# One-hot feature transform on TensorE with one gathered block: accumulating gathers replaced by slot additions on VectorE, and all early rounded weight parts made by ScalarE

## The chip, the cores and the metric

The kernel runs on all 8 cores of one Trainium2 chip. Each core does the same program on its own eighth of the batch and shares nothing with the others but the memory of the chip. The metric is the device time of one execution in microseconds (us), that of the slowest core; smaller is better.

## What is computed

A small evaluation network for 2048 positions. Each position has two sides (white, black) of 30 feature indices out of 4476. The reference makes a 0/1 vector of each side (an index that occurs twice still counts once), multiplies it by the transform weights, clips, and runs three small layers:

```
def transform(idx):
    feats = _one_hot_features(idx)          # zeros, .set(1.0) at the 30 indices
    return jnp.clip(feats @ ft_w.T, -1.0, 1.0)      # 4476 -> 512
h = jnp.concatenate([transform(white), transform(black)], axis=1)
h = jax.nn.relu(h @ w1.T + b1)   # 1024 -> 512
h = jax.nn.relu(h @ w2.T + b2)   # 512 -> 256
h = jax.nn.relu(h @ w3.T + b3)   # 256 -> 128
out = h @ wo.T + bo              # 128 -> 1
```

## The kernel before

A core has 256 positions times 2 sides, that is four blocks of 128 sides. Three blocks (BLOCKS, numbered 0 to 2) go through TensorE; the fourth is gathered from memory.

**The three blocks.** VectorE compares the indices with tables of codes (L357): high_hot and low_hot are 0/1 rows for the upper and the lower seven bits of an index. It does so in 24 groups, two at a time after the first two. TensorE multiplies the two (count, L514, four small matmuls a group), and ScalarE turns each group of counts into 0/1 in multihot (place_multihot, L461). count(g) waits until ScalarE has placed group g-3 (a ring of three). Eight groups are one block. Then TensorE multiplies multihot by the transform's weights, 35 tiles of 128 rows and 512 columns, three blocks each (multiply, L519). float32 weights are split in two: high_part, the rounded value (made by ScalarE in make_high, L471, or by VectorE, L366), and low_part, what is left (make_low, L251, VectorE). Tiles are made in pairs. The high parts of the first tiles are multiplied while groups of blocks 1 and 2 are still being counted (meet_high), one tile between two counts; then come the low parts of tiles 0 to 11, then tile after tile.

**Rings.** stage holds 16 tiles (8 pairs) as loaded, high_part and low_part 12 tiles (6 pairs). SyncE issues the load of pair p (a chunk of 2 tiles, 0.5 MB) when low_part of pair p-8 is made; ScalarE makes high_part of pair p when TensorE is through with pair p-6. Pairs 0 to 16 and half of 17 are transform weights, the rest is w1.

**The gathered block.** GpSimd issues 30 indirect DMAs (L288), each of which brings one row of 512 floats for each of 128 sides: 0.26 MB. GATHER_PLAN says into which of the ten slots of sums each goes: gathers 0 to 9 fill the slots; 10 to 17 add onto slots 2 to 9 while they land (compute_op add); 18 to 29 overwrite slots of 2 to 9 once VectorE has added them away. add_slots(fill) (L389) adds a pair of slots onto slots 0 and 1; there are ten such fills, the last two and three of the others after the transform's low parts. Rows wanted are computed by VectorE in three pieces (mark); a repeated index is sent to a row of zeros. Between gathers 2 to 11 GpSimd writes a spacer (L307, 800 columns) that only takes time.

**VectorE's order is written out by hand**: comparisons, with the casts of pairs 1 and 4 among them (HIGH_AFTER, after groups 10 and 18); low parts of pairs 0 to 17, with add_slots ahead of some (ADDED_BEFORE); then add_slots(5), add_slots(6), clip(0), add_slots(7), clip(1), hidden0_low(0), low part of pair 18, hidden0_low(1), clip(2), add_slots(8), add_slots(9), the last addition and the clip of the gathered block. An instruction that waits holds up all that stand behind it.

**The end of TensorE's work.** The last five transform tiles are done block by block (end_tiles), block 0, then block 2, then block 1; turn(i) (L596) transposes a clipped block and so waits for clip(i). turn(0) stands ahead of the first tile of the last block, turn(1) behind that tile. Then come layer 1 (L602) with turn(2) and turn(3), and the small layers.

## Time and profile before

| | |
|---|---|
| median of 3 runs | 95.84 us (95.52 to 95.88) |
| the profiled execution | 95.57 us |
| span of its slowest core (core 3), first to last instruction | 93.8 us |
| spans of the eight cores | 91.9 to 93.8 us |
| TensorE busy | 87.1 us, 93% |
| VectorE / ScalarE / GpSimd busy | 69.5 / 41.9 / 52.4 us |
| read from memory | 20.18 MB, 215 GB/s over the span |

All rows below are of core 3 where nothing else is said, in us from its first instruction. 1.8 us of the profiled execution lie outside of the span. A timeline row has start, duration, engine, line, operation and tiles; what stands in brackets is the time for which the engine had been idle and what ended it.

### The profile page before, as it was taken

The numbers are of one execution on the slowest core, as the hardware profiler recorded it, in microseconds if no ns is written. First come the engines' busy times: TensorE is split into PE (matmuls) and PEld (weight loads), VectorE is DVE, ScalarE is ACT, GpSimd is POOL, SyncE is SP. The second block draws the span as 40 slices with busy tenths as digits, with TensorE's granted clock in tenths as the row PEclk, the third lists the DMA queues.
The fourth block names the chain that finished last, engine by engine and source line by source line (L and its number), as shares of the span: only waits on it lengthen the run. The fifth ranks groups of instructions, "written<-read, shape, count | busy, mean of one in ns | idle before, by whom it ended". The sixth has DMA issues, their size and how long they took to land.

```text
span 93.8 us, 1322 instructions; the slowest of 8 cores (91.9 to 93.8 us)
## 1 busy us (share of the span) xinstructions
PE 87.1 (93%) x475; PEld 68.7 (73%) x475; DVE 69.5 (74%) x96; ACT 41.9 (45%) x60; POOL 52.4 (56%) x47
## 2 busy tenths in 40 slices
PE   4999985999999999999999999999976999999981
PEld 1355753776777888888888888888844899999960
DVE  0389999999999919897491954595079899999520
ACT  2424978796891048724444424230002832206252
POOL 7447998999999888888887170448720000000000
PEclk9999999759999999999999999999999999999999
DMA  1989999999957899999999999999992450000000
GB/s 17 152 250 292 313 302 330 278 327 313 298 210 219 154 265 275 268 293 293 288 303 292 296 316 326 300 336 271 331 334 110 79 208 0 0 0 0 7 0 0
DMA packets 7216, 20.28 MB, mean 216 GB/s; under 512 B 1336, under 2 KB 1833, under 8 KB 7209
## 3 DMA queue, kind: packets, MB, share of 16 engines
q1 hardware_dynamic: 4027, 12.06, 41.2%
q0 software_dynamic: 2912, 7.87, 32.3%
q10 hardware_dynamic: 270, 0.26, 1.0%
q8 instruction: 4, 0.07, 0.3%
q14 instruction: 3, 0.02, 0.1%
HBM read 20.18 MB, written 0.00 MB: 215 GB/s over the span
## 4 chain that ended last, share of the span: by engine, by line
DMA 31%; POOL 30%; PE 20%; issue 8%; DVE 6%; ACTq 1%; ACT 1%; POOLq 0%; DVEq 0%
DMA sums<-feature_rows_dram,rows_wanted 27%; POOL sums L288 21%; PE banks L602 12%; POOL spacer L307 8%; DVE sums L389 4%; DMA codes<-codes_dram 4%; PE banks L676 2%; PE banks L519 2%; PE banks L596 2%; PE banks L667 1%; PE banks L686 1%; DVE clipped L410 1%; ACTq L455 1%; DVE high_hot L357 0%; PE banks L692 0%
## 5 line engine op out<-in xcount | busy, mean ns | idle before, releaser
L288 POOL DMA_INDIRECT sums<-feature_rows_dram,rows_wanted x29 | 40.9, 1410 | 14.0 <-DVE sums L389 6.6
L519 PE MATMUL banks<-high_part,multihot 128*128 128x512 f32 x105 | 34.7, 417 | 0.0
L519 PE MATMUL banks<-low_part,multihot 128*128 128x512 f32 x105 | 29.3, 389 | 0.0
L471 ACT ACTIVATE high_part<-stage 128x1024 fp32r<-128x1024 f32 (+1 forms) x20 | 20.5, 1038 | 19.5 <-PE banks L519 10.1
L251 DVE TENSOR_TENSOR low_part<-stage,high_part 128x1024 fp32r<-128x1024 f32 (+1 forms) x22 | 25.7, 1196 | 4.6 <-ACT high_part L471 4.1
L519 PEld LDWEIGHTS banks<-high_part,multihot 128*128 128x128 f32 x105 | 20.1, 194 | 4.0 <-ACT multihot L461 0.6
L519 PEld LDWEIGHTS banks<-low_part,multihot 128*128 128x128 f32 x105 | 19.7, 188 | 4.0
L389 DVE TENSOR_TENSOR sums<-sums 128x1024 f32<-128x1024 f32 x10 | 12.2, 1222 | 9.6 <-DMA sums<-feature_rows_dram,rows_wanted 9.5
L514 PE MATMUL banks<-high_hot,low_hot 120*128 120x140 f16 x96 | 16.4, 306 | 1.6 <-DVE low_hot L357 1.5
L461 ACT ACTIVATE multihot<-banks 128x560 fp32r<-128x560 f32 x24 | 14.6, 643 | 7.3 <-PE banks L514 6.8
L514 PEld LDWEIGHTS banks<-high_hot,low_hot 120*128 120x128 f16 x96 | 9.4, 123 | 7.6 <-DVE low_hot L357 4.1
L537 PE MATMUL banks<-zeros 128*128 128x512 f16 x21 | 8.5, 518 | 1.4 <-POOL zeros L293 1.4
L357 DVE TENSOR_TENSOR high_hot<-codes,high 120x1120 f16<-120x1120 f16 (+1 forms) x13 | 8.9, 688 | 0.0
L489 ACT ACTIVATE hidden_high<-banks 128x512 fp32r<-128x512 f32 x4 | 2.4, 599 | 14.3 <-PE banks L596 14.3
L357 DVE TENSOR_TENSOR low_hot<-codes,low 120x1024 f16<-120x1024 f16 (+1 forms) x13 | 8.3, 640 | 0.2 <-DMA codes<-codes_dram 0.2
L307 POOL MEMSET spacer<- 128x800 f16 x10 | 8.4, 842 | 0.0
L500 ACT ACTIVATE stage<-banks,bias 128x256 f32<-128x256 f32 (+1 forms) x8 | 3.2, 421 | 7.3 <-PE banks L602 4.5
L602 PE MATMUL banks<-hidden_high,high_part 128*128 128x256 f32 x32 | 5.6, 283 | 0.0
L602 PE MATMUL banks<-hidden_high,low_part 128*128 128x256 f32 x32 | 5.6, 282 | 0.0
L602 PE MATMUL banks<-hidden_low,high_part 128*128 128x256 f32 x32 | 5.5, 279 | 0.0
L537 PEld LDWEIGHTS banks<-zeros 128*128 128x128 f16 x21 | 2.6, 128 | 3.9 <-issue 2.2
L602 PEld LDWEIGHTS banks<-hidden_high,high_part 128*128 128x128 f32 x32 | 4.6, 188 | 0.1
(42 smaller groups left out, 49.3 us busy)
## 6 DMA issues: line engine op xcount, KB each, us to landing
stage<-weight_tiles_dram SPq DMA_DIRECT2D x21, 512.0 KB, 13.6
w_sb<-w_dram SPq DMA_DIRECT2D x1, 512.0 KB, 3.8
sums<-feature_rows_dram,rows_wanted POOLq DMA_INDIRECT x29, 10.5
stage<-weight_tiles_dram SPq DMA_DIRECT2D x1, 256.0 KB, 19.8
codes<-codes_dram ACTq DMA_DIRECT2D x1, 131.2 KB, 3.0
w_sb<-w_dram SPq DMA_DIRECT2D x1, 128.0 KB, 4.5
codes<-codes_dram ACTq DMA_DIRECT2D x1, 120.0 KB, 3.6
identity<-identity_dram SPq DMA_DIRECT2D x1, 64.0 KB
```

Source lines behind the costliest of these rows:

```text
L251: return engine.tensor_tensor(low_part[:, in_ring(pair, RING), :], stage[:, in_ring(pair, STAGE_RING), :], high_part[:, in_ring(pair, RING ...
L288: nc.gpsimd.indirect_dma_start(out=sums[:, slot, :], out_offset=None, in_=feature_rows, in_offset=bass.IndirectOffsetOnAxis(ap=rows[:, num ...
L307: nc.gpsimd.memset(spacer[:, :], 0.0).then_inc(spacer_steps, 1)
L357: last = nc.vector.tensor_tensor(hot[:, slots, :, :], table.unsqueeze(1).to_broadcast(shape), wanted[:, quads].rearrange("p (g q) -> p g q ...
L389: nc.vector.tensor_tensor(sums[:, 0:KEPT, :], sums[:, 0:KEPT, :], sums[:, slot:slot + 2, :], ALU.add).then_inc(slots_added, 1)
L461: nc.scalar.activation(multihot[:, :, g * GROUP_COLUMNS:(g + 1) * GROUP_COLUMNS].rearrange("p h (q b) -> p h q b", b=QUAD), count_ring[:, ...
L471: nc.scalar.activation(high_part[:, in_ring(pair, RING), :], stage[:, in_ring(pair, STAGE_RING), :], ACT.Copy).then_inc(high_made, 1)
L500: nc.scalar.activation(to, source, ACT.Relu, bias=bias[:, column:column + 1]).then_inc(layer_read, 1)
L514: last = nc.tensor.matmul(count_ring[:, g % COUNT_RING, q, 0:COUNTS], low_hot[:, g % HOT_RING, :, q], high_hot[:, g % HOT_RING, :, q], sta ...
L519: return nc.tensor.matmul(transform[:, b, :], multihot[:, tile, b * TILE:(b + 1) * TILE], part[:, tile % RING, :], start=tile == FIRST_ORD ...
L537: nc.tensor.matmul(transform[:, 0, :], zeros[:, 0:TILE], zeros[:, :], start=True, stop=True)
L602: last = nc.tensor.matmul(layer1[:, t, 0:ROWS], part[:, tile % RING, t * TILE:(t + 1) * TILE], hidden[:, side, m, :], stop=final, start=si ...
```

## The change

- The additions in the DMA are gone. Gathers 10 to 29 all overwrite, in turn, slots 2 to 9, each pair once VectorE has added away what it held. So there are 14 fills instead of ten. Of these 13 stand among the low parts: two ahead of pair 0, one each ahead of pairs 3, 7, 8, 9, 10, 11, 12, 14, 15, 16 and 17; the last one stands behind hidden0_low(0). clip(0) now stands right behind the low part of pair 17.
- VectorE makes no high part any more. ScalarE makes pairs 0 to 3 ahead of groups 4, 9, 12 and 18, and pairs 4 and 5 behind the last group.
- TensorE multiplies the high parts of tiles 0 to 5 among the counts (before: 0 to 7), then 6 and 7 for blocks 0 and 1, and waits for all groups ahead of block 2. Three warming matmuls (L537) between the first counts are gone: 18 instead of 21.
- The spacer is 400 columns wide instead of 800 and stands ahead of gathers 2 to 9 instead of 2 to 11.
- The load of low_codes is issued by SyncE, second in its queue, instead of by ScalarE.

```diff
-GATHER_PLAN += [(KEPT + slot, True) for slot in range(SLOTS)]
 GATHER_PLAN += [(KEPT + number % SLOTS, False) for number in range(ACTIVE - len(GATHER_PLAN))]
...
-HIGH_BEFORE = {4: 0, 9: 2, 13: 3, 20: 5}
-HIGH_AFTER = {10: 1, 18: 4}
-ADDED_BEFORE = {11: 1, 13: 1, 14: 1, 16: 1, 17: 1}
-FIRST_ORDER, SECOND_ORDER, THIRD_ORDER = [*range(8)], [8, 9], [10, 11]
+HIGH_BEFORE = {4: 0, 9: 1, 12: 2, 18: 3}
+ADDED_BEFORE = {0: 2, 3: 1, 7: 1, 8: 1, 9: 1, 10: 1, 11: 1, 12: 1, 14: 1, 15: 1, 16: 1, 17: 1}
+FIRST_TILES, SECOND_TILES, THIRD_TILES = range(6), range(6, 8), range(8, 12)
...
-TILES_BEFORE_COUNTS = [[1, 1, 1, 1, 1, 1, 1, 1], [1, 1, 2, 1, 1, 1, 1], []]
-WARMING = {0: 10, 2: 4}
+TILES_BEFORE_COUNTS = [[1, 1, 0, 1, 1, 0, 1, 1], [1, 1, 1, 0, 1, 1, 1]]
+WARMING = {0: 10, 1: 1, 2: 4, 4: 1, 6: 1, 8: 1}
...
-SPACED = range(2, 12)
+SPACED = range(2, 10)
...
-        spacer = sb("spacer", [TILE, 800], F16)
+        spacer = sb("spacer", [TILE, 400], F16)
...
             sp.dma_start(index[:, :], indices).then_inc(index_loaded, 16)
+            sp.dma_start(low_codes, code_table[:, COUNTS:COUNTS + TILE, :]).then_inc(low_codes_loaded, 16)
             sp.dma_start(listed[:, :], gather_indices).then_inc(listed_loaded, 16)
...
-                if g in HIGH_AFTER:
-                    pair = HIGH_AFTER[g]
-                    wait_loaded(dve, pair)
-                    nc.vector.tensor_copy(high_part[:, in_ring(pair, RING), :], stage[:, in_ring(pair, STAGE_RING), :])\
-                        .then_inc(high_made_dve, 1)
...
-            add_slots(5)
-            add_slots(6)
             clip(0)
-            add_slots(7)
+            make_low(EARLY_PAIRS - 1)
             clip(1)
             make_hidden0_low(0)
-            make_low(EARLY_PAIRS - 1)
+            add_slots(fill)
             make_hidden0_low(1)
-            clip(2)
-            add_slots(8)
-            add_slots(9)
             dve.wait_ge(slots_added, len(FILLS))
             nc.vector.tensor_tensor(sums[:, 0, :], sums[:, 0, :], sums[:, 1, :], ALU.add).then_inc(slots_added, 1)
+            clip(2)
...
             act.dma_start(high_codes, code_table[:, 0:COUNTS, :]).then_inc(high_codes_loaded, 16)
-            act.dma_start(low_codes, code_table[:, COUNTS:COUNTS + TILE, :]).then_inc(low_codes_loaded, 16)
...
-            for pair in range(FIRST_PAIRS, EARLY_PAIRS):
+            for pair in range(len(HIGH_BEFORE), EARLY_PAIRS):
                 make_high(pair)
...
-                for _ in range(WARMING.get(g, 1)):
+                for _ in range(WARMING.get(g, 0)):
...
-            meet_high(0, FIRST_ORDER)
-            meet_high(1, FIRST_ORDER)
-            meet_blocks(SECOND_ORDER, (0, 1))
-            meet_high(2, FIRST_ORDER)
-            meet_blocks(SECOND_ORDER, (2,))
-            meet_blocks(THIRD_ORDER, range(len(BLOCKS)))
+            meet_high(0, FIRST_TILES)
+            meet_high(1, FIRST_TILES)
+            meet_blocks(SECOND_TILES, (0, 1))
+            pe.wait_ge(multihot_ready, GROUPS)
+            meet_blocks(FIRST_TILES, (2,))
+            meet_blocks(SECOND_TILES, (2,))
+            meet_blocks(THIRD_TILES, range(len(BLOCKS)))
```

## Rows read from the trace of the kernel before

**Rows 1.** The profile's page, part 1: busy time, share of span, instructions.

```profile
PE 87.1 (93%) x475; PEld 68.7 (73%) x475; DVE 69.5 (74%) x96; ACT 41.9 (45%) x60; POOL 52.4 (56%) x47
```

**Rows 2.** Table of stretches; after the times: TensorE clock, DMA share, GB/s.

```profile
17.30:21.00 3.70, 3.70 (x20) 2.58 (x20) 3.70 (x6) 3.37 (x6) 3.38 (x5) 0.54 1.00 323
40.50:65.00 24.50, 24.50 (x110) 20.27 (x108) 16.16 (x14) 8.51 (x8) 15.44 (x13) 1.00 1.06 304
```

**Rows 3.** Timeline of TensorE, counting stage, to the start of the low parts.

```profile
15.97 0.68 PE L514 MATMUL banks<-high_hot,low_hot 120*128 120x140 f16 x4 [1.13 <-DVE low_hot L357]
...
17.51 0.71 PE L514 MATMUL banks<-high_hot,low_hot 120*128 120x140 f16 x4
...
18.54 0.71 PE L514 MATMUL banks<-high_hot,low_hot 120*128 120x140 f16 x4
...
27.14 0.69 PE L514 MATMUL banks<-high_hot,low_hot 120*128 120x140 f16 x4
27.57 4.96 PE L519 MATMUL banks<-high_part,multihot 128*128 128x512 f32 x20
32.36 8.32 PE L519 MATMUL banks<-low_part,multihot 128*128 128x512 f32 x36
```

**Rows 4.** Timeline of VectorE, counting stage and the first low parts.

```profile
13.04 1.64 DVE L366 CAST high_part<-stage 128x1024 fp32r<-128x1024 f32 x1
...
19.63 0.98 DVE L366 CAST high_part<-stage 128x1024 fp32r<-128x1024 f32 x1
...
26.11 6.90 DVE L251 TENSOR_TENSOR low_part<-stage,high_part 128x1024 fp32r<-128x1024 f32 x6
```

**Rows 5.** Timeline of ScalarE, counting stage.

```profile
10.23 1.05 ACT L471 ACTIVATE high_part<-stage 128x1024 fp32r<-128x1024 f32 x1
11.18 2.22 ACT L461 ACTIVATE multihot<-banks 128x560 fp32r<-128x560 f32 x4
...
26.33 2.22 ACT L461 ACTIVATE multihot<-banks 128x560 fp32r<-128x560 f32 x4
```

**Rows 6.** The same timeline of TensorE on core 1.

```profile
31.52 8.32 PE L519 MATMUL banks<-low_part,multihot 128*128 128x512 f32 x36
```

**Rows 7.** Timeline of TensorE around the turns of blocks.

```profile
67.04 0.39 PE L519 MATMUL banks<-low_part,multihot 128*128 128x512 f32 x1
...
70.54 0.66 PE L596 MATMUL banks<-identity,clipped 128*128 128x128 f32 x4 [0.85 <-DVE clipped L410]
...
72.27 0.66 PE L596 MATMUL banks<-identity,clipped 128*128 128x128 f32 x4 [0.60 <-DVE clipped L410]
```

**Rows 8.** Timeline of VectorE, middle: additions 3, 5, 6 and low parts 14, 15, 17.

```profile
52.83 2.35 DVE L251 TENSOR_TENSOR low_part<-stage,high_part 128x1024 fp32r<-128x1024 f32 x2
...
57.62 1.23 DVE L389 TENSOR_TENSOR sums<-sums 128x1024 f32<-128x1024 f32 x1 [2.43 <-DMA sums<-feature_rows_dram,rows_wanted]
...
62.27 1.22 DVE L251 TENSOR_TENSOR low_part<-stage,high_part 128x1024 fp32r<-128x1024 f32 x1
64.23 1.23 DVE L389 TENSOR_TENSOR sums<-sums 128x1024 f32<-128x1024 f32 x1 [0.74 <-DMA sums<-feature_rows_dram,rows_wanted]
68.66 1.22 DVE L389 TENSOR_TENSOR sums<-sums 128x1024 f32<-128x1024 f32 x1 [3.21 <-DMA sums<-feature_rows_dram,rows_wanted]
```

**Rows 9.** DMA queues from 41 to 54 us: packets, MB, share of 16 engines.

```profile
q1 hardware_dynamic: 701, 2.55, 54.0%
q0 software_dynamic: 700, 1.27, 53.3%
```

**Rows 10.** The same from 56 to 63 us.

```profile
q1 hardware_dynamic: 325, 1.18, 51.7%
q0 software_dynamic: 326, 1.06, 49.7%
```

**Rows 11.** Timeline of GpSimd: gathers 10 (adding) and 22 (overwriting).

```profile
26.21 2.59 POOL L288 DMA_INDIRECT sums<-feature_rows_dram,rows_wanted x1 [0.16 <-issue]
...
53.69 1.18 POOL L288 DMA_INDIRECT sums<-feature_rows_dram,rows_wanted x1 [1.98 <-DVE sums L389]
```

More of the change, by code:

```diff
@@ L201, in nnue_kernel @@
         high_made = sem("high_made")
-        high_made_dve = sem("high_made_dve")
         low_made = sem("low_made")
@@ L239, in wait_high @@
         def wait_high(engine, tile):
-            pair = tile // PAIR
-            by_dve = sum(other <= pair for other in HIGH_AFTER.values())
-            if pair in HIGH_AFTER.values():
-                engine.wait_ge(high_made_dve, by_dve)
-            else:
-                engine.wait_ge(high_made, pair - by_dve + 1)
+            engine.wait_ge(high_made, tile // PAIR + 1)
         def wait_loaded(engine, pair):
@@ L397, in _ @@
                 make_low(pair)
-            assert fill == 5
+            assert fill == len(FILLS) - 1
             def make_hidden0_low(i):
@@ L519, in multiply @@
                 return nc.tensor.matmul(transform[:, b, :], multihot[:, tile, b * TILE:(b + 1) * TILE],
-                                        part[:, tile % RING, :], start=tile == FIRST_ORDER[0] and part is high_part,
+                                        part[:, tile % RING, :], start=tile == FIRST_TILES[0] and part is high_part,
                                         stop=tile == HIGHS - 1 and part is low_part)
```

## The prediction

> **What bounds the kernel now.** I read the profile in this order: the page's busy times, the table of stretches, then the timelines of TensorE, VectorE and ScalarE side by side, the DMA queues, and GpSimd last. TensorE is busy for 93% of the span [rows 1] and has no gap from the start of the low parts at 32.36 to the turns; the stretch from 40.5 to 65 is 24.50 of 24.50 us busy [rows 2, 3]. So no edit can gain anything in that middle. It can only start it earlier, shorten the turns behind it, or break it by a part that comes late. Three things limit the rest.
>
> The counting stage is a chain of three engines. TensorE waits 1.13 us for a comparison at 15.97, because VectorE spent 1.64 us on the cast of pair 1 [rows 3, 4]. Soon after, its clock is at the lower level, 1.2 GHz, for most of 17.3 to 21.0 (0.54 of full on average) [rows 2], and a count with the matmul behind it takes 1.03 us (17.51 to 18.54) [rows 3]. ScalarE, which places the counts, finishes the last group only at 26.33 + 2.22 = 28.55 [rows 5].
>
> At the turns TensorE idles 0.85 and 0.60 us for clip(0) and clip(1) [rows 7]. The reason is VectorE's hand-written order: add_slots(6) stands ahead of clip(0), and gather 23 let it start only at 68.66 [rows 8].
>
> DMA is saturated under the whole middle (share 1.06) [rows 2]. TensorE doesn't notice, as the parts are made well ahead: the low part of pair 17 is made at 62.27 + 1.22 = 63.49 and used at 67.04 [rows 7, 8]. That is the cover to watch.
>
> **Part 1: counting.** The two casts go from VectorE (1.64 + 0.98 = 2.6 us [rows 4]), and the 1.13 us wait with them. ScalarE makes four high parts among the groups as before (pairs 0 to 3 for 0, 2, 3, 5), but it no longer runs out of counts. I add up its work from 11.18 on, after the high part of pair 0: groups 4 to 23 are 20 placements at 2.22 / 4 = 0.555 us, and pairs 1, 2, 3 cost 1.05 us each [rows 5]: 11.1 + 3.15 = 14.25, so 25.4 without any idle. I add 0.2 for group 8, whose comparison still comes last, and 0.5 for group 17, whose count stands on TensorE behind the wait for all 16 groups of block 0 and 1. That makes 26.1 instead of 28.55. Is TensorE slower than that? From group 10, which I put at 14.8 (15.97 less the wait), 14 counts at 27.57 - 27.14 = 0.43 and eleven matmuls at 0.24 (a twentieth of 32.36 - 27.57 = 4.79) to twice that are 8.7 to 11.3 us [rows 3], so 23.5 to 26.1: no later than ScalarE. VectorE, 2.6 us lighter, is ahead of both.
>
> Behind the last placement TensorE has 20 matmuls left (8 of block 2, 12 of tiles 8 to 11) at the same 4.79 us: 26.1 + 4.8 = 30.9 for the first low part, instead of 32.36. **Gain 1.5 us.** Core 1, whose clock stayed up, starts its low parts at 31.52 [rows 6], so 0.84 us of this core's lateness is its own late index and its clock; core 1 gains 0.6 at least. I bound the gain by 0.1 (the lower clock comes again and costs four steps of 1.03 less 0.43 + 0.24 us, 1.4 us, none of it hidden) and 2.5 (all that ScalarE gains). I take 1.5, from the chain that ends last.
>
> High parts 4 and 5 are moved behind group 23 on ScalarE: ready at 27.2 and 28.2; TensorE wants them after 8 and 14 of its 20 matmuls, 28.0 and 29.5. They are hidden, with 0.8 us to spare. Removed warming matmuls and the shorter memset of the spacer cost nothing by themselves; the first risks the clock (rival B). low_codes moves on SyncE ahead of listed and of all loads of stage, which slip by one issue, under 0.6 us. ScalarE's first use of stage is at 10.23 behind four placements [rows 5], and nothing waits.
>
> **Part 2: additions and low parts.** VectorE gets 14 additions of 1.22 us instead of ten [rows 8]. Two now stand before the low part of pair 0: 2.4 us, the 2.6 us of the casts. So that part is made about when it was (26.11 + 1.15 [rows 4]), TensorE wants it at 30.9, and the loads of pairs 8 and on start as before. From pair 7 on, an addition and a low part cost 2 x 1.15 = 2.3 us (6.90 / 6 each, pipelined [rows 4]) against TensorE's 8.32 / 6 = 1.39 us a pair in the first low pass, in which pairs 0 to 5 are already made, and 2.72 us a pair (24.5 us for nine [rows 2]) later. VectorE keeps up if the DMA does.
>
> Does it? Before the low part of pair 17, chunks 8 to 17 (10 x 0.524 MB) and gathers 10 to 27 (18 x 0.262 MB) must land, 9.96 MB, from 27.5 on. While gathers added, queue 0 moved 1.27 MB in 700 packets for 53% of the engines' time; when they overwrite, 1.06 MB in 326 packets for 50% in little more than half the time [rows 9, 10]. So an adding gather has packets of half the size at the same price. The two queues get equal packet counts in both views, thus plain gathers get half of the bytes, not a third. At 2.24 MB in 7 us, 0.32 MB/us [rows 10], 9.96 MB are 31.1 us, to 58.6; I add 2 us for the gap until the first loads run. Then high part 1.05, addition and low part 2.4: ready at 64.1. TensorE wants it at 67.04 - 1.5 = 65.5. **Cost 0, cover 1.4 us**; at the rate under adding gathers (3.82 MB in 13 us, 0.294 [rows 9]) it is 2.8 us later, a stall of 1.4. That is the far bound; I take none, since gathers 18 to 21 landed at such a pace (additions 3 and 5 both waited for theirs, 57.62 to 64.23, four gathers in 6.6 us, 1.65 each [rows 8]).
>
> The Trainium skill speaks of this sharing: DMA: Bandwidth & Descriptors, section Queues, rings and completion order, says that each engine takes queues in turn, packet by packet; by that rule, the trace agrees (700 to 701, 326 to 325).
>
> **Part 3: the turns.** clip(0) now stands behind the low part of pair 17, not behind additions 5 and 6: it is ready when the block is. clip(1) stands behind the low part of pair 18 alone. Both waits go: 0.85 + 0.60 [rows 7]. **Gain 1.45 us.** What is late next? Addition 13 stands ahead of hidden0_low(1), which layer 1 wants about 4 us after turn(0); gathers 28 and 29 are issued after addition 9, which stands ahead of low part 14 (52.83 before [rows 8]), and should be down by 66, while it stands behind turn(0), at about 69.5. The final sum ahead of clip(2) costs 0.6 us under 2 us of cover.
>
> **The sum** against the profiled execution: 95.57 - 1.5 - 1.45 = 92.6. The median of the runs is 0.27 above that execution: 92.9. Core 3 has the longest span of the eight; with 93.8 - 2.95 = 90.9 it is below all that the cores have now, and the others lose waits of the same kinds, so I let it set the time still.
>
> **Rivals.**
> A. The forecast, 92.9 (own range 92.0 to 94.0), chance 0.60.
> B. The start gives nothing: fewer warming matmuls leave gaps between counts 3 and 8 and TensorE stays at 1.2 GHz longer, or ScalarE is held up. For it: a wait preceded the low stretch here, and a step then takes 1.03 us. Against: that wait is the one that goes. 95.84 - 1.45 = 94.4; chance 0.12.
> C. The turns give nothing: another link (addition 13, the low part of pair 18) takes the place of addition 6. 95.84 - 1.5 = 94.3; chance 0.09.
> D. The DMA breaks the middle, the slower side. If gathers get a third of the bytes (0.098 MB/us [rows 9]) while chunks are queued (14 of them, 7.1 MB at 0.196, to 63.6), 13.5 gathers have landed by then; the rest to gather 27 come at 0.32 by 67.3, and VectorE, which now has additions 10 to 12 ahead of low parts 15 to 17, ends pair 17 at about 71.2. TensorE stalls 5.7 us, of which 2.95 are paid by the gains: 98.6. It decides from a low part 17 later than 65.5, and turns to a loss from 68.4. For it: one in-order engine now ties weight parts to 18 gathers. Against: equal packets. Chance 0.15.
> E. GpSimd's descriptors. Gather 10, beside dense low parts, took 2.59 us; if that is VectorE's doing, gathers 10 to 27 at 2.59 each are 47 us from 26.2, so gather 27 is issued at 73 and the low part of pair 17 comes 8 us or more after 65.5: over 101 us. Against: gather 22 took 1.18 in the midst of two low parts (52.83 to 55.18) [rows 8, 11]; the slow ones were adding. Chance 0.04. The Trainium skill has the rule for it (SBUF — State Buffer, on the shared port pair: a VectorE instruction with two SBUF inputs holds up a GpSimd one that reads SBUF); gather 22 shows little of it.
>
> **Range and chances.** 0.5% is about what a measurement of this kernel can tell from no change. A, B and C are faster, 0.81 less 0.02 for their ends; a mild D (stall under 3 us) is a third of D and within or faster. Faster 0.80, same 0.06, slower 0.14. The range 91.8 to 95.6 holds A, B, C and the mild D.
>
> **What would show it.** First low part at 30.9, no idle for a comparison at 16, ScalarE's last placement at 26.1 (part 1). Queue 0 with packets of full size from 27 on, TensorE without a gap up to the turns, low part 17 before 65.5 (part 2; a gap for VectorE there is D). No idle ahead of turn(0) and turn(1) (part 3). Gathers of 1.0 to 1.5 us (against E). The forecast is wrong if the low parts run late or the clock stays down.

## The result, and the profile after

| | before | after |
|---|---|---|
| median | 95.83 us (95.52 to 95.88) | 101.53 us (101.32 to 103.51), 4 runs |
| ratio | | 1.059 [1.056, 1.063] |
| profiled execution | 95.57 us | 101.48 us |
| span of the slowest core | 93.8 us (core 3) | 99.7 us (core 0) |
| spans of the eight cores | 91.9 to 93.8 us | 94.8 to 99.7 us |

The change costs 5.7 us; 92.9 was predicted, and the range ended at 95.6. Medians hold all runs; the ratios leave out runs in which the cores of one die ran longer at a lower clock, or that were over 1.5% above the fastest. All rows of after are of core 0 unless said otherwise. Two parts of its page: busy time and the granted clock in 40 slices, and the group of additions:

```profile
PE 89.1 (89%) x472; PEld 69.9 (70%) x472; DVE 71.7 (72%) x98; ACT 43.1 (43%) x62; POOL 46.0 (46%) x45
...
PEclk9999999999999999999999999999655999999999
...
L376 DVE TENSOR_TENSOR sums<-sums 128x1024 f32<-128x1024 f32 x14 | 17.2, 1229 | 11.0 <-DMA sums<-feature_rows_dram,rows_wanted 11.0
```

VectorE now stands idle for 11.0 us ahead of additions, until gathered rows arrive, and TensorE's clock falls in slices 29 to 31. The timeline of TensorE shows both, beside [rows 3, 7]:

```profile
13.74 0.67 PE L496 MATMUL banks<-high_hot,low_hot 120*128 120x140 f16 x4 [0.58 <-DVE low_hot L349]
...
25.97 5.82 PE L501 MATMUL banks<-high_part,multihot 128*128 128x512 f32 x24
31.63 8.32 PE L501 MATMUL banks<-low_part,multihot 128*128 128x512 f32 x36
...
57.92 0.96 PE L501 MATMUL banks<-low_part,multihot 128*128 128x512 f32 x3 [0.97 <-DVE low_part L242]
...
68.32 0.50 PE L501 MATMUL banks<-low_part,multihot 128*128 128x512 f32 x1 [1.48 <-DVE low_part L242]
...
72.10 0.79 PE L501 MATMUL banks<-low_part,multihot 128*128 128x512 f32 x1 [2.57 <-DVE low_part L242]
72.69 0.63 PE L501 MATMUL banks<-high_part,multihot 128*128 128x512 f32 x1
73.12 0.63 PE L501 MATMUL banks<-low_part,multihot 128*128 128x512 f32 x1
...
76.96 0.78 PE L579 MATMUL banks<-identity,clipped 128*128 128x128 f32 x4
```

Three waits for low parts (of pairs 12, 16 and 17), 5.02 us together, where before had none. Behind the last one matmuls start 0.43 us apart (72.69, 73.12), up to turn(0) at 76.96. The table of stretches (columns as in [rows 2]; the clock is the third value from the right) has the level:

```profile
56.00:66.00 10.00, 9.03 (x41) 7.13 (x39) 7.82 (x8) 3.77 (x4) 5.11 (x4) 1.00 1.01 332
66.00:72.00 6.00, 2.05 (x8) 1.05 (x6) 4.58 (x4) 0.06 (x1) 0.00 (x0) 0.87 0.50 188
72.00:77.00 5.00, 4.90 (x12) 3.73 (x13) 1.87 (x3) 0.00 (x0) 0.00 (x0) 0.50 0.38 131
```

TensorE was busy 2.05 of the 6 us up to 72; in the last wait its clock fell, and it then ran at 1.2 GHz (0.50) for 5 us, though busy all the while. It isn't so on every core: core 1 waited 1.50 and 1.63 us at the same two places and kept its clock (its row has 1.00 from 66 to 78). The timeline of VectorE (beside [rows 4, 8]) says why the parts were late:

```profile
27.47 3.49 DVE L242 TENSOR_TENSOR low_part<-stage,high_part 128x1024 fp32r<-128x1024 f32 x3
...
42.91 1.23 DVE L376 TENSOR_TENSOR sums<-sums 128x1024 f32<-128x1024 f32 x1 [1.73 <-DMA sums<-feature_rows_dram,rows_wanted]
...
47.75 1.25 DVE L376 TENSOR_TENSOR sums<-sums 128x1024 f32<-128x1024 f32 x1 [2.48 <-DMA sums<-feature_rows_dram,rows_wanted]
...
65.90 1.23 DVE L376 TENSOR_TENSOR sums<-sums 128x1024 f32<-128x1024 f32 x1 [0.71 <-DMA sums<-feature_rows_dram,rows_wanted]
67.04 1.22 DVE L242 TENSOR_TENSOR low_part<-stage,high_part 128x1024 fp32r<-128x1024 f32 x1
69.69 1.23 DVE L376 TENSOR_TENSOR sums<-sums 128x1024 f32<-128x1024 f32 x1 [1.42 <-DMA sums<-feature_rows_dram,rows_wanted]
70.83 1.22 DVE L242 TENSOR_TENSOR low_part<-stage,high_part 128x1024 fp32r<-128x1024 f32 x1
```

These are additions 5, 6, 11 and 12 and the low parts of pairs 0 to 2, 16 and 17. Low part 17 stands behind addition 12, which waits for gather 27: it is made at 72.05, where the forecast had it wanted at 65.5 and made at 64.1. ScalarE's last placements end at 23.26 + 3.65 = 26.9, beside 28.55 in [rows 5]:

```profile
23.26 3.65 ACT L443 ACTIVATE multihot<-banks 128x560 fp32r<-128x560 f32 x6
26.80 2.00 ACT L453 ACTIVATE high_part<-stage 128x1024 fp32r<-128x1024 f32 x2
```

DMA queues from 41 to 54 us and from 56 to 63 us (beside [rows 9, 10]), then from 28 to 68 us, then from 28 to 70 us:

```profile
q1 hardware_dynamic: 643, 2.34, 53.7%
q0 software_dynamic: 542, 1.77, 44.5%
...
q1 hardware_dynamic: 332, 1.21, 51.4%
q0 software_dynamic: 328, 1.07, 48.9%
...
q1 hardware_dynamic: 1937, 6.92, 55.6%
q0 software_dynamic: 1518, 4.99, 40.7%
...
q1 hardware_dynamic: 1998, 7.05, 53.7%
q0 software_dynamic: 1599, 5.24, 40.3%
```

Packets of queue 0 are larger, as foreseen (1.77 MB in 542, against 1.27 in 700). But over the whole middle the weights' queue brought 6.92 MB; my sum had given it 5.24. By 70 us all 14 loads and all 20 gathers were down (7.05 and 5.24 MB), at 0.293 MB/us.

The balance of core 0, from its own timelines: turn(0) stood at 68.95 before and stands at 76.96. Of these 8.0 us the waits are 5.0 and the low clock 2.4 (eleven matmuls in 4.86 us instead of 2.50); the start is 0.14 earlier, and some 0.7 are left.

### The profile page after: what moved, and what is told of

Its sections match the earlier page's. It is cut to its first block, busy times and chain, and to the rows that moved or that the text cites. A ratio compares the mean times of both kernels' runs of the same rounds, so it can differ in the third digit from the quotient of the medians.

```text
span 99.7 us, 1322 instructions; the slowest of 8 cores (94.8 to 99.7 us)
## 1 busy us (share of the span) xinstructions
PE 89.1 (89%) x472; PEld 69.9 (70%) x472; DVE 71.7 (72%) x98; ACT 43.1 (43%) x62; POOL 46.0 (46%) x45
## 4 chain that ended last, share of the span: by engine, by line
DMA 36%; PE 25%; POOL 13%; issue 13%; DVE 9%; SPq 1%; ACT 1%; DVEq 0%; ACTq 0%; POOLq 0%
DMA sums<-feature_rows_dram,rows_wanted 31%; PE banks L585 12%; POOL sums L280 11%; PE banks L501 7%; DVE low_part L242 5%; DMA listed<-gather_indices_dram 5%; DVE sums L376 3%; PE banks L659 2%; PE banks L579 2%; POOL spacer L299 2%; PE banks L650 1%; PE banks L669 1%; SPq L249 0%; PE banks L675 0%; ACT stage L482 0%
## 5 line engine op out<-in xcount | busy, mean ns | idle before, releaser
L280 POOL DMA_INDIRECT sums<-feature_rows_dram,rows_wanted x29 | 38.2, 1318 | 14.0 <-issue 7.5
L501 PE MATMUL banks<-low_part,multihot 128*128 128x512 f32 x105 | 31.2, 407 | 5.0 <-DVE low_part L242 5.0
L501 PE MATMUL banks<-high_part,multihot 128*128 128x512 f32 x105 | 34.2, 417 | 0.1
L453 ACT ACTIVATE high_part<-stage 128x1024 fp32r<-128x1024 f32 (+1 forms) x22 | 22.6, 1040 | 23.4 <-DMA stage<-weight_tiles_dram 16.0
L501 PEld LDWEIGHTS banks<-low_part,multihot 128*128 128x128 f32 x105 | 20.5, 196 | 10.5 <-DVE low_part L242 6.3
L376 DVE TENSOR_TENSOR sums<-sums 128x1024 f32<-128x1024 f32 x14 | 17.2, 1229 | 11.0 <-DMA sums<-feature_rows_dram,rows_wanted 11.0
L496 PE MATMUL banks<-high_hot,low_hot 120*128 120x140 f16 x96 | 15.5, 305 | 1.9 <-DVE low_hot L349 1.4
L443 ACT ACTIVATE multihot<-banks 128x560 fp32r<-128x560 f32 x24 | 14.0, 647 | 6.6 <-PE banks L496 6.3
L519 PE MATMUL banks<-zeros 128*128 128x512 f16 x18 | 7.0, 521 | 1.4 <-POOL zeros L285 1.4
L390 DVE TENSOR_TENSOR hidden_low<-banks,hidden_high 128x512 fp32r<-128x512 f32 x4 | 2.8, 690 | 3.1 <-ACT hidden_high L471 3.1
```

Of the source, the lines that this page charges most:

```text
L280: nc.gpsimd.indirect_dma_start(out=sums[:, slot, :], out_offset=None, in_=feature_rows, in_offset=bass.IndirectOffsetOnAxis(ap=rows[:, num ...
L376: nc.vector.tensor_tensor(sums[:, 0:KEPT, :], sums[:, 0:KEPT, :], sums[:, slot:slot + 2, :], ALU.add).then_inc(slots_added, 1)
L390: nc.vector.tensor_tensor(hidden0_low[to], turned[i % 2].rearrange("p (m n) -> p m n", n=TILE), hidden0_high[to].bitcast(F32), ALU.subtrac ...
L443: nc.scalar.activation(multihot[:, :, g * GROUP_COLUMNS:(g + 1) * GROUP_COLUMNS].rearrange("p h (q b) -> p h q b", b=QUAD), count_ring[:, ...
L453: nc.scalar.activation(high_part[:, in_ring(pair, RING), :], stage[:, in_ring(pair, STAGE_RING), :], ACT.Copy).then_inc(high_made, 1)
L496: last = nc.tensor.matmul(count_ring[:, g % COUNT_RING, q, 0:COUNTS], low_hot[:, g % HOT_RING, :, q], high_hot[:, g % HOT_RING, :, q], sta ...
```

## The experiments

The kernel before took 95.77 to 97.66 us on the chips used, so I compare ratios to it on the same chip. "Changed" is the changed kernel. It was timed again beside one of the experiments, with a ratio of 1.045 [1.040, 1.050], so its cost is 4.5 to 5.9%.

### Do additions hold the low parts back?

**a1_late_adds.** Changed, with additions 10 to 13 behind the low parts:

```diff
-ADDED_BEFORE = {..., 12: 1, 14: 1, 15: 1, 16: 1, 17: 1}
+ADDED_BEFORE = {..., 12: 1, 14: 1}
             clip(0)
             make_low(EARLY_PAIRS - 1)
+            add_slots(fill)
             clip(1)
             make_hidden0_low(0)
-            add_slots(fill)
+            add_slots(fill + 1)
             make_hidden0_low(1)
+            clip(2)
+            add_slots(fill + 2)
+            add_slots(fill + 3)
...
-            clip(2)
```

> The changed kernel with additions 10, 11 and 12 taken from ahead of the low parts of pairs 15, 16 and 17 and put behind the low part of pair 18, between the clips (12 and 13 behind clip(2)). Theory H (head of line): the gathers come at 1.9 us apiece because eight slots are filled and emptied with about 10 us from issue to landing, and VectorE, in order, holds low parts 16 and 17 back behind additions 11 and 12. Then TensorE's waits of 1.48 and 2.57 us and the low clock behind them go: 5 to 6.5 us less than the changed kernel, 94 to 96.5 us. Theory W (weights): the low parts are late because their own loads (chunks 16 and 17, landed near 60 and 62) are late; then both waits stay and the time stays near 101.

Measured: 95.80 us, ratio 0.998 [0.991, 1.004]. The waits ahead of pairs 16 and 17 are gone and the clock stays up. Every wait left in TensorE's timeline from 45 us to the last layer (core 5, the slowest), lines shifted by 3:

```profile
54.90 0.98 PE L504 MATMUL banks<-low_part,multihot 128*128 128x512 f32 x3 [2.05 <-DVE low_part L242]
71.49 0.66 PE L582 MATMUL banks<-identity,clipped 128*128 128x128 f32 x4 [0.47 <-DVE clipped L397]
```

So the place of four additions in VectorE's order is worth the whole loss against the kernel before. The wait at 54.90 stands behind addition 8 in the same manner.

**c1_spread.** a1 with additions 5 to 9 later as well:

```diff
-ADDED_BEFORE = {0: 2, 3: 1, 7: 1, 8: 1, 9: 1, 10: 1, 11: 1, 12: 1, 14: 1}
+ADDED_BEFORE = {0: 2, 3: 1, 7: 1, 8: 1, 11: 1, 13: 1, 14: 1, 15: 1, 16: 1}
```

> a1_late_adds with additions 5 to 9 also later: ahead of the low parts of pairs 11, 13, 14, 15 and 16 instead of 9, 10, 11, 12 and 14. In a1 TensorE still waited 2.05 us for low part 12 at 54.9, behind addition 8, whose gathers let it start at 52.49. Theory H (a low part is late only because an addition ahead of it waits for a gather): this wait goes too, 1 to 2 us less than a1, near the kernel with the counting part alone: 93.7 to 94.5 us. If later additions hold the slots and so the gathers back by as much, it stays at 95 to 96.

Measured: 94.12 us, ratio 0.983 [0.980, 0.987]: 1.7% below before. No core waits for a low part any more; the timeline of TensorE on core 1 has one wait from 45 us to the last layer:

```profile
70.29 0.66 PE L582 MATMUL banks<-identity,clipped 128*128 128x128 f32 x4 [0.48 <-DVE clipped L397]
```

### What does the low clock cost?

**a2_filler**, and the same kernel once more as **d1_filler_again** with **d2_changed_again** beside it: matmuls of zeros into the turn's bank ahead of the last two waits of block 0.

```diff
+FILLING = {HIGHS - 3: 6, HIGHS - 1: 8}
...
+                    for _ in range(FILLING.get(tile, 0) if b == TURN_ORDER[0] else 0):
+                        nc.tensor.matmul(turn_bank, zeros[:, 0:TILE], zeros[:, :], start=True, stop=True)
```

> The changed kernel with 6 and 8 matmuls of zeros into a bank not in use, ahead of TensorE's waits for low parts 16 and 17 in the first block's last tiles. They do no work of the reference. The waits themselves stay. If TensorE's idle waits bring the lower clock (0.5 for 6.8 us from about 70 us on), the clock stays at 1.00 there and 2 to 2.5 us are won: about 99. If the clock falls for another reason, the time is the changed kernel's or more: 101.5 or above.

> The same kernel as a2_filler (14 matmuls of zeros under TensorE's waits for low parts 16 and 17; they do no work of the reference), measured beside the changed kernel on the same chip. If the idle waits bring the lower clock, no core but an odd one shows it after 66 us, and the time is 2 us or more below the changed kernel's: 98.5 to 99.5. If the clock costs nothing that the waits don't, it is equal: 101.5.

> The changed kernel itself, beside its filler: 101.5 us, with most cores at 0.5 of the clock for 3.4 to 6.8 us around 70 to 77 and their turn(0) near 76 to 77 instead of 72 on a core that kept its clock.

Measured: a2 100.5 us (98.56 to 101.53), without a ratio. Then d1 100.57 us, ratio 1.030 [1.023, 1.036], beside d2 101.72 us, ratio 1.045 [1.040, 1.050]. Mean spans are 96.6 and 98.5 us. d1's timeline of TensorE, core 5:

```profile
66.54 1.47 PE L564 MATMUL banks<-zeros 128*128 128x512 f16 x6
69.55 0.50 PE L503 MATMUL banks<-low_part,multihot 128*128 128x512 f32 x1 [1.53 <-DVE low_part L244]
...
70.58 1.90 PE L564 MATMUL banks<-zeros 128*128 128x512 f16 x8
72.83 0.50 PE L503 MATMUL banks<-low_part,multihot 128*128 128x512 f32 x1 [0.34 <-DVE low_part L244]
73.16 0.39 PE L503 MATMUL banks<-high_part,multihot 128*128 128x512 f32 x1
73.39 0.40 PE L503 MATMUL banks<-low_part,multihot 128*128 128x512 f32 x1
```

Behind the same lateness (addition 12 starts at 68.8 in the mean of the cores, 68.9 in d2) the matmuls are 0.23 us apart instead of 0.43. From 66 to 78 us every core of d1 has 1.00, where seven of d2's eight fell. By the ratios the low clock is worth 1.5 us of the time (1.9 us of the mean span); the lateness itself is the rest.

### Why are the gathers late?

Three candidates: GpSimd issues too slowly (E), the ring of eight slots, and what shares the DMA. I read each run by the starts of additions 5 and 12 on all eight cores and by TensorE's waits for low parts from 45 to 76 us:

```
mean of eight cores      addition 5   addition 12   waits   ratio
changed                     42.6         68.6        4.25   1.059
changed, again (d2)         42.3         68.9        4.70   1.045
e1_spaced_on                42.6         68.4        4.39   1.050
f1_three_spacers            45.7         69.9        4.45   1.068
f2_five_spacers             48.1         73.9        6.03   1.105
c4_slots10                  40.6         66.2        2.62   1.038
g1_hold_w1                  42.8         66.7        2.46   1.014
a1_late_adds                42.3         73.7        0.71   0.998
c1_spread                   43.0         72.7        0      0.983
```

**e1_spaced_on**, spacers ahead of gathers 10 to 16 too:

```diff
-SPACED = range(2, 10)
+SPACED = range(2, 17)
```

> The changed kernel with spacers also ahead of gathers 10 to 16. In the changed kernel GpSimd takes 1.97 + 0.30 us for each of them while VectorE has no gap, and queue 0 moves only 1.33 MB from 28 to 44 us. A spacer adds 0.6 to 1 us to each. If GpSimd's pace there is what makes the gathers late, additions 5 and 6 start later by 2 to 5 us and TensorE's waits in the middle and the time grow by 2 us or more: above 103.5. If the DMA queues or the ring of slots set the pace, a slower GpSimd hides behind them: 101.5.

Measured: 101.0 us, ratio 1.050 [1.045, 1.056]. It tells little: the gathers themselves got shorter (1.66 us), so with a spacer they came 2.28 us apart, as without (2.27).

**f1_three_spacers** and **f2_five_spacers** slow GpSimd down in earnest (f2 with 5 in place of 3):

```diff
+                if number in range(SPACED[-1] + 1, 17):
+                    for extra in range(3):
+                        pool.wait_ge(spacer_steps, len(SPACED) + 3 * (number - SPACED[-1] - 1) + extra)
+                        nc.gpsimd.memset(spacer[:, :], 0.0).then_inc(spacer_steps, 1)
```

> The changed kernel, with three memsets of the spacer ahead of each of gathers 10 to 16. In the changed kernel these gathers were issued 2.27 us apart (28.68 to 42.30, core 0), and one spacer ahead of each left that at 2.28 us, since the gather itself got shorter (1.66 instead of 1.97), so that run had not slowed GpSimd at all. Three spacers of 0.45 us with a gather of 0.95 and the gaps are at least 2.9 us. If GpSimd's pace between 28 and 42 us is what makes the gathers late, six of them come about 4 us later, additions 5 to 12 with them where they have no reserve, and the time rises by 2 to 4 us over 101.5. If the DMA's share is what makes them late, GpSimd runs ahead of it and has time to give away: the time stays within 0.5 us of the changed kernel's 101.5.

> The same with five spacers: at least 3.8 us from gather to gather, so gather 16 is issued 9 us later than in the changed kernel. If GpSimd's pace binds, the time is 5 to 9 us over 101.5, and addition 5 starts at about 47 instead of 42.9. If the DMA's share binds (1.33 MB in 16 us are 3.2 us a gather), only what is slower than 3.2 shows, and the later gathers catch up as queue 0 is alone more often: 1 to 3 us over.

Measured: f1 102.5 us, ratio 1.068 [1.059, 1.077]; f2 105.97 us, ratio 1.105 [1.093, 1.117]. Timeline of GpSimd in f1, core 6:

```profile
30.03 1.69 POOL L280 DMA_INDIRECT sums<-feature_rows_dram,rows_wanted  x1 [0.29 <-issue]
31.71 1.42 POOL L299 MEMSET spacer<- 128x400 f16 x3
33.43 1.69 POOL L280 DMA_INDIRECT sums<-feature_rows_dram,rows_wanted  x1 [0.29 <-issue]
```

3.40 us apart; gather 16 is issued at 46.10 instead of 40.03. In the mean of the cores gather 13 is issued 3.3 us later (35.86 instead of 32.58), and addition 5, which takes it, starts 3.1 us later: there GpSimd's pace comes through nearly in full. Gather 27 is issued 5.0 us later (63.61 instead of 58.59), but addition 12, which takes it and stands ahead of low part 17, only 1.2. So GpSimd's pace has a part in the first late additions and little in the last one. The time, 1.0 us more, shows even less than that, since only two cores of f1 fell to the low clock between 66 and 78 us, where seven of the changed kernel's did. A faster GpSimd was not tried. At five spacers the delay comes through (addition 12 at 73.9, 4.4 us in the time).

**c4_slots10** (`SLOTS = 10` in place of 8), and **c5_spread_slots10**, the same in c1:

> The changed kernel with ten slots for gathers instead of eight; all else the same. If the gathers are late because of the ring of slots (each pair waits for an addition that waits for the pair four before), a fifth pair in flight brings them 20 to 25% closer (3.8 to about 3.0 us a pair), and the waits of 1.48 and 2.57 us for low parts 16 and 17 fall by most of it: 96 to 98.5 us. If the DMA engines' share is the limit, pairs keep landing 3.5 to 4 us apart, the waits stay and the time is 100.5 to 101.5.

> c1_spread with ten slots. With the additions out of the way of the low parts, it should be c1_spread's time or up to 0.5 us less by either theory, since TensorE waits for nothing in the middle: 93.5 to 94.5.

Measured: c4 99.29 us, ratio 1.038 [1.033, 1.042]; c5 94.86 us, ratio 0.991 [0.987, 0.996]. Waits of c4's core 6, timeline of TensorE:

```profile
66.85 0.50 PE L501 MATMUL banks<-low_part,multihot 128*128 128x512 f32 x1 [1.42 <-DVE low_part L242]
...
70.12 0.80 PE L501 MATMUL banks<-low_part,multihot 128*128 128x512 f32 x1 [2.08 <-DVE low_part L242]
```

A fifth pair of slots brings addition 12 forward by 2.4 us and takes 38% of the waits. It gives a head start and not a quicker pace: gather 10 is issued at 23.98 instead of 26.33 in the mean of the cores, as it needn't wait for addition 0, but from addition 6 to addition 12 it is 21.9 us here and 20.9 in the changed kernel. My expectation for "the ring" (pairs 20 to 25% closer) did not come. It is part of the cause, and worth nothing once the order is mended (c5 is 0.7 us slower than c1, on the same chip).

**g1_hold_w1** and, in c1, **g2_spread_hold_w1**: the last three loads of stage (layer-1 weights) wait for the low part of pair 15.

```diff
+                if c >= 19:
+                    wait_low(sp, PAIR * 15)
```

> The changed kernel, with the last three loads of stage (chunks 19 to 21, 1.31 MB of layer-1 weights) held back until the low part of pair 15 is made. In the changed kernel SyncE issued all 14 loads between 28.72 and 59.36, and my byte sum in Part 2 had counted only ten of them (up to chunk 17); the gathers shared the DMA with the rest too. If those loads are why gathers 22 to 27 came late, 1.31 MB at the measured 0.30 MB/us come out of their way: additions 11 and 12 about 4 us earlier, TensorE's waits at 68 and 72 (4.05 us on core 0) and the low clock behind them gone or nearly, and the time is 95.5 to 97.5. If the pace is set by the ring of eight slots and the way from issue to landing alone, additions 11 and 12 stay at 65.9 and 69.7 and the time at 101 to 102.

> The best kernel so far (the changed one with additions 5 to 13 moved to later places, 94.12 us) with the same three loads held back. It had no wait left in the middle, so earlier gathers give nothing there. If layer 1 finds its weights in time, 94.1 within 0.4; a loss of 0.5 to 2 us if the held loads are late for their high and low parts.

Measured: g1 98.22 us, ratio 1.014 [1.005, 1.023]; g2 94.59 us, ratio 0.975 [0.968, 0.982]. Against d2, whose chip gave the kernel before about the same time (97.66 and 97.61), g1 is 3.5 us faster, and 3.0 by the ratios. In the changed kernel SyncE issued all 14 loads between 28.72 and 59.36 (timeline of SyncE, after):

```profile
28.72 30.64 SPq L259 DMA_DIRECT2D stage<-weight_tiles_dram  x14
```

and in g1 the waits of TensorE on its slowest core, 4, are

```profile
66.60 0.50 PE L503 MATMUL banks<-low_part,multihot 128*128 128x512 f32 x1 [1.77 <-DVE low_part L242]
...
69.41 0.50 PE L503 MATMUL banks<-low_part,multihot 128*128 128x512 f32 x1 [1.61 <-DVE low_part L242]
```

Core 4 is the exception: it alone falls to the low clock between 66 and 78 us, and it alone waits for a gather ahead of addition 12 (0.45 us). On the seven others the gather is there first, and VectorE goes from addition to low part without a gap (g1, core 0):

```profile
62.17 1.23 DVE L378 TENSOR_TENSOR sums<-sums 128x1024 f32<-128x1024 f32 x1 [0.38 <-DMA sums<-feature_rows_dram,rows_wanted]
...
66.87 1.22 DVE L378 TENSOR_TENSOR sums<-sums 128x1024 f32<-128x1024 f32 x1
68.00 1.22 DVE L242 TENSOR_TENSOR low_part<-stage,high_part 128x1024 fp32r<-128x1024 f32 x1
```

Addition 12 comes 2.0 to 2.3 us earlier, where I had expected 4. But as VectorE itself was the later one, this is the least that the gathers gained, and says nothing against the byte sum. TensorE still waits 1.07 or 1.08 us for low part 17 on six cores, since an addition and a low part take VectorE 2.27 us, and TensorE is through with a pair of block 0's last tiles in four matmuls of 0.23. In time the loads are the largest of the three causes tried; in waits (2.46 us against c4's 2.62) and at addition 12 (66.7 against 66.2) they are no more than the slots, and the difference in time goes with the clock, which fell on four cores of c4 and on one of g1.

### The parts of the change alone

**b1_counting_only**, and again as **b1_again**: the kernel before with the counting part alone.

```diff
-HIGH_BEFORE = {4: 0, 9: 2, 13: 3, 20: 5}
-HIGH_AFTER = {10: 1, 18: 4}
+HIGH_BEFORE = {4: 0, 9: 1, 12: 2, 18: 3}
+HIGH_AFTER = {}
...
-TILES_BEFORE_COUNTS = [[1, 1, 1, 1, 1, 1, 1, 1], [1, 1, 2, 1, 1, 1, 1], []]
-WARMING = {0: 10, 2: 4}
+TILES_BEFORE_COUNTS = [[1, 1, 0, 1, 1, 0, 1, 1], [1, 1, 1, 0, 1, 1, 1]]
+WARMING = {0: 10, 1: 1, 2: 4, 4: 1, 6: 1, 8: 1}
...
```

> The kernel before with the counting part of the change alone: ScalarE makes all of pairs 0 to 5, TensorE's order of high parts and its 18 warming matmuls as in the changed kernel; gathers, spacers, queues and additions as before. The prediction's part 1 expects the first low part 1.5 us earlier (30.9 for 32.4) and 94.3 us. If the moved load of low_codes was what took half of it in the changed kernel, this one keeps the 1.5; if ScalarE's chain was mis-sized, the gain is 0.9 or less here too.

> The same kernel as b1_counting_only (the counting part of the change alone), measured again beside the others: 94.3 us, 1.5 us less than the kernel before, with core 3's kind of wait at the second turn (0.6 us) still there.

Measured: 94.36 us, ratio 0.978 [0.964, 0.992], and 94.62 us, ratio 0.981 [0.973, 0.989], which rests on two of six runs (the medians of all are 94.62 and 95.77, 1.2% apart). Low parts start at 30.84 in the mean of the cores, against 31.98 before. A wait at a turn is still there (TensorE, core 3):

```profile
71.15 0.66 PE L597 MATMUL banks<-identity,clipped 128*128 128x128 f32 x4 [0.60 <-DVE clipped L410]
```

**b2_clips_first**: the kernel before with its last block of VectorE's order turned round.

```diff
             add_slots(5)
-            add_slots(6)
             clip(0)
-            add_slots(7)
             clip(1)
             make_hidden0_low(0)
-            make_low(EARLY_PAIRS - 1)
+            add_slots(6)
             make_hidden0_low(1)
+            add_slots(7)
+            make_low(EARLY_PAIRS - 1)
             clip(2)
```

> The kernel before with clip(0), clip(1) and hidden0_low(0) ahead of additions 6 and 7 (and the low part of pair 18 behind both). The prediction's part 3 expects TensorE's waits of 0.85 and 0.60 us ahead of the turns to go and 94.4 us on the core that is last, less on cores whose waits were 0.3 to 0.6: 94.4 to 95.3. If another link takes their place, the time stays at 95.8.

Measured: 96.69 us, ratio 1.002 [0.995, 1.008]. Nothing waits at turn(0) or turn(1), but layer 1 waits 0.21 us for the low part of pair 18, and turn(3), the gathered block, 1.03 (TensorE, core 2):

```profile
80.53 0.66 PE L596 MATMUL banks<-identity,sums 128*128 128x128 f32 x4 [1.03 <-DVE sums L428]
```

**a4_no_dma_add**: the kernel before, its gathers 10 to 17 overwriting. It leaves eight of the thirty rows out of the sums, and only measures what adding costs.

```diff
-                    compute_op=ALU.add if again else ALU.bypass).then_inc(gathered[slot], 16)
+                    compute_op=ALU.bypass).then_inc(gathered[slot], 16)
```

> The kernel before with gathers 10 to 17 overwriting instead of adding, order and waits the same (so eight of the thirty rows are left out of the sums; it measures only what adding in the DMA costs). If adding is what makes GpSimd slow, gathers 10 to 17 drop from 2.3 to about 1.2 us. If it is VectorE's dense two-input instructions, they stay near 2. Queue 0 should move full-size packets (0.15 MB/us in place of 0.10), so that gather pairs land about 3.4 us apart in place of 5.5. Time: within 1 us of 95.8, since TensorE doesn't wait for gathers before the turns; 94.4 if the waits ahead of the turns go with it.

Measured: 94.43 us, ratio 0.986 [0.980, 0.992]. The turns wait no longer. So adding in the DMA did cost something, some 1.3 us. Two things changed with it, and this run doesn't part them: the packets, and GpSimd's instruction, which took 1.35 us in the mean of gathers 10 to 17 and all cores instead of 2.11.

**a3_codes_back** and, in c1, **e2_spread_codes_back**: the load of low_codes back on ScalarE.

```diff
-            sp.dma_start(low_codes, code_table[:, COUNTS:COUNTS + TILE, :]).then_inc(low_codes_loaded, 16)
...
+            act.dma_start(low_codes, code_table[:, COUNTS:COUNTS + TILE, :]).then_inc(low_codes_loaded, 16)
```

> The changed kernel with the load of low_codes issued by ScalarE again, so that listed is second in SyncE's queue. In the changed kernel listed landed at 6.65 instead of 4.01, gather 0 started at 7.55 instead of 4.90 and VectorE waited 0.54 and 0.59 us for low_codes and listed. If that is what ate half of the start's gain, the first low part comes 0.5 to 1 us earlier than in the changed kernel and gathers start near 5; the end gains as much or more, since gathers are ahead: 99.5 to 100.8. If nothing hangs on it: 101.5.

> c1_spread with the load of low_codes back on ScalarE's queue, as in a3. a3 was at most 0.3 us below the changed kernel; the same here would give 93.8 to 94.2, and would be the fastest version if it holds.

Measured: a3 101.25 us, ratio 1.059 [1.052, 1.066]; e2 94.56 us, ratio 0.983 [0.978, 0.988], c1's own. In the mean of the cores gather 0 starts at 4.79 in a3 instead of 6.68, and the low parts at 30.84 instead of 31.10 (30.95 in d2). Cores of one run differ by 1.4 us and more there, so the low parts' difference is not shown to be real. At the end of the kernel nothing is left of it.

## Why the prediction was wrong

**Part 2 failed, at its byte sum and at "Cost 0, cover 1.4 us".** The sum took ten loads and 18 gathers, 9.96 MB, and had gather 27 down at 60.6; it was there at 69.69 on core 0. Three things were wrong in it.

- It stopped at chunk 17, the last that low part 17 needs, as if queue 1 then fell silent. But a ring lets the loads run eight pairs ahead: the four behind it (1.84 MB) were issued by 59.36, ahead of the last gathers. With them the sum at its own rate is 27.5 + 2 + 11.80 / 0.32 = 66.4, and at the 0.294 of its own far bound, near the 0.293 that the queues then moved, 69.6. I had counted all 14 in rival D, and not in the forecast. g1 shows that this counts: at least 2.0 us at addition 12 for the last three loads.
- It took the gathers as bytes in one pot. They aren't: each may be issued only when an addition has freed its slot, and additions stand in order among low parts. Queue 0 had equal packets with queue 1 from 56 to 63 (328 and 332), but 1518 to 1937 over 28 to 68. c4 shows the ring's part, a head start of 2.4 us at addition 12 without a quicker pace. The pace at which I read gathers 18 to 21, 1.65 us each [rows 8], was nearly right (additions 6 to 12 are 21.94 us for twelve gathers, 1.83 each); the lag at which that pace began was what I didn't ask for.
- It asked when a part is ready, and not what stands ahead of it. Gather 27 had no business on the path of low part 17; the hand-written order put it there. a1 and c1 show that this alone makes the difference between a loss of 4.5 to 5.9% and a gain of 1.7%, with the gathers no earlier. It also set VectorE's 2.3 us for an addition and a low part against TensorE's 2.72 us a pair, which holds up to the last five tiles only: there block 0 takes a pair in 0.9 us, as the rest of g1's waits shows.

**Rival D was the case that came, and its price was short.** Its place (the parts of pairs 16 and 17 behind additions 11 and 12), its low part 17 at 71.2 (72.05) and its stall of 5.7 us (5.0 on core 0, 4.25 in the mean) were near. It came to 98.6 for two reasons. It left out that TensorE's clock falls behind such waits: 1.5 us of the time by d1 and d2, 2.4 on core 0. And it paid the stall with 2.95 us of gains, of which only the start was real.

**Part 1 was right in its mechanism; its term was too large here.** The wait for a comparison went from 1.13 to 0.58 us, ScalarE's last placement from 28.55 to 26.9 (26.1 forecast; ScalarE waited 0.74 and 0.44 us for counts, where the sum had 0.2 and 0.5), the first low part from 31.98 to 31.10 in the mean of the cores: 0.9 us for the forecast 1.5. Alone in b1 it is 1.1 us earlier, and the time falls by 1.9 to 2.2% by the ratios. The late gathers took all of this in the changed kernel. My "under 0.6 us" for the moved low_codes was too small, as gather 0 started 1.9 us later by it, but nothing of that reached the end (a3, e2). Rival B did not come as I put it, but its clock did on some cores: from 14 to 18 us cores 4, 6 and 7 ran at 0.65, 0.62 and 0.70 of full clock, while the five others had 1.00. Before, six of eight fell between 16 and 20 us (0.57 to 0.72).

**Part 3 was too large.** No turn waits in the changed kernel, but TensorE is late there, which hides what the move gives. b2 moves the clips in the kernel before, where four additions still stand behind them: both waits go and the time doesn't change, since layer 1 then waits 0.21 us for the low part of pair 18 and turn(3) 1.03 us for the gathered sum. In the kernel before that is rival C, with the final sum as the link beside the one that it named. In c1, which has no late part and has clip(0) right behind low part 17 as in the changed kernel, turn(1) waits 0.47 or 0.48 us on every core; before, the turns waited 0.86 us in the mean of the cores (1.45 on core 3, from which I took the term). But b1, which leaves VectorE's order as it was, waits 0.59 and 0.43 us in its two profiles. So no run shows a gain from this part, and 1.45 us was the wait of the worst core.

**Rival E.** GpSimd's gathers did take 1.97 us among dense low parts and additions, less than its 2.59, and gather 27 was issued at 58.99 on core 0 and not at 73. Issuing them 1.1 us further apart made addition 12 1.2 us later (f1). It is no more than a contribution.

What stays open: how the lateness of addition 12 divides among GpSimd's pace at its start, the ring and the bytes. Ten slots together with held loads weren't tried. b1, c1 and g2 (ratios 0.978 and 0.981, 0.983, 0.975) can't be told apart, and each is below both kernels. In its best order the whole change is thus not shown to be worth more than its counting part, and no gain or loss is shown for the additions that it moves to VectorE.

## What to carry to other kernels

Ahead of an instruction on an in-order engine, put only such waits as end before its own inputs are there: work that nobody needs soon (here a sum for the last block) goes behind the parts that feed the bound engine, whatever the average pace says. When you add up bytes up to a deadline, count everything that the queues may have issued by then, also what is not needed by then, and ask for each stream what releases its next transfer. Price a wait of the bound engine with what follows it: here the clock added a third to a half of the wait's own length.

## What the runs showed of the hardware that I had not expected

GpSimd's gather is slow beside a dense VectorE. Timeline of GpSimd, after; VectorE works without a gap from 27.47 to 41.18, around the first two rows, and stands idle from 45.27 to 47.75, around the last:

```profile
30.95 1.97 POOL L280 DMA_INDIRECT sums<-feature_rows_dram,rows_wanted  x1 [0.30 <-issue]
...
37.76 1.96 POOL L280 DMA_INDIRECT sums<-feature_rows_dram,rows_wanted  x1 [0.30 <-issue]
...
46.50 0.94 POOL L280 DMA_INDIRECT sums<-feature_rows_dram,rows_wanted  x1 [0.30 <-issue]
```

Six gathers in a row took 1.96 to 1.97 us beside VectorE's subtractions and additions of two inputs, and 0.94 us when it idled. It isn't every such instruction: the gathers at 47.75 and 51.26 began within 0.02 us of an addition of 1.25 us and took 0.95 and 0.94. With a spacer ahead (e1) each took 1.66, and the period stayed. The Trainium skill (SBUF — State Buffer, Who interferes with whom) says that a VectorE instruction with two SBUF inputs contends with a GpSimd instruction that reads SBUF, and infers that the making of descriptors is spared. The trace fits the first, as a gather reads its row numbers from there (rows_wanted); whether the time goes into that read or into the descriptors no run here parts.

Packets of an adding gather are little more than half as large at the same price each: 1.27 MB in 700 packets [rows 9] against 1.07 MB in 328. In the same stretch of the DMA's time (41 to 54) queue 0 brought 1.77 MB in place of 1.27.

On core 0 TensorE's clock fell in the second of two waits, 1.48 and 2.57 us with four matmuls between them, and came back after 5 us of unbroken work at half speed. Fourteen matmuls of zeros in these waits kept it up (d1).
